# A blocked inverse of 32x32 triangles, and a zeroed tile moved from one engine's start into its loop

**Trace summary.** One profiled execution on the slowest core, in us unless ns is written; L12 is line 12 of the kernel. 1 busy time (PEld: TensorE's weight loads), 2 busy tenths in 40 slices (PEclk: granted clock), 3 DMA queues, 4 the chain that ended last, 5 costly groups with the idle time before them and its releaser, 6 DMA issues.

```text
span 618.8 us, 15935 instructions; the slowest of 8 cores (610.8 to 618.8 us)
## 1 busy us (share of the span) xinstructions
PE 517.4 (84%) x6122; PEld 395.2 (64%) x6122; DVE 455.1 (74%) x988; ACT 382.9 (62%) x764; POOL 330.3 (53%) x301
## 2 busy tenths in 40 slices
PE   0983444769989989899898999989989899898975
PEld 0773431446867768677677676766867668676753
DVE  3399893785679768897778877788778787787612
ACT  2232223244686677876877768777687776876643
POOL 3170232865784655746656566565676555655500
PEclk9975555567889999999999999999999999999997
DMA  7731001432032562336624346234462330633400
GB/s 157 244 99 42 3 2 31 172 111 66 36 94 70 175 158 74 105 70 153 164 65 120 77 128 193 61 99 100 116 192 75 93 104 6 180 86 95 113 1 8
DMA packets 25371, 60.96 MB, mean 99 GB/s; under 512 B 3920, under 2 KB 7248, under 8 KB 24528
## 3 DMA queue, kind: packets, MB, share of 16 engines
q1 hardware_dynamic: 25296, 59.95, 36.3%
HBM read 47.09 MB, written 12.85 MB: 97 GB/s over the span
## 4 chain that ended last, share of the span: by engine, by line
PE 52%; DVE 12%; issue 8%; ACT 7%; POOL 4%; ACTq 0%; POOLq 0%; DVEq 0%
PE bank L1694 13%; PE bank L1795 7%; PE bank L1822 7%; PE bank L1756 7%; PE bank L1812 4%; PE bank L1779 4%; PE bank L1733 3%; PE bank L1871 3%; DVE rot_a L1426 3%; DVE rot_b L1432 2%; PE bank L1751 2%; PE bank L1766 2%; ACT kT L1213 2%; ACT v L1223 2%; POOL qk L1072 1%
## 5 line engine op out<-in xcount | busy, mean ns | idle before, releaser
L1082 POOL TENSOR_TENSOR qk<-qk,rn 128x512 f32<-128x512 f32 x96 | 101.5, 1067 | 72.7 <-DVE rn L1457 71.6
L1072 POOL TENSOR_TENSOR qk<-rot_a,rot_b 128x512 f32<-128x512 f32 x96 | 122.6, 1281 | 30.8 <-DVE rot_b L1432 21.5
L1091 POOL TENSOR_TENSOR pr<-pr,prec 128x512 f32<-128x512 f32 x48 | 55.5, 1157 | 78.4 <-DVE prec L1491 78.4
L1426 DVE TENSOR_TENSOR rot_a<-bank,rot 128x512 f32<-128x512 f32 x96 | 66.0, 687 | 31.5 <-PE bank L1694 28.6
L1694 PE MATMUL bank<-w_hi,xs_hi 128*128 128x512 f32 x144 | 69.7, 484 | 12.6 <-DVE xs_lo L1412 10.8
L1193 ACT ACTIVATE sq<-bank 128x512 f32<-128x512 f32 x96 | 57.2, 596 | 30.1 <-DVE rot_b L1432 29.6
L1733 PE MATMUL bank<-ident,qk 128*128 128x128 f32 x384 | 62.0, 286 | 9.9 <-POOL qk L1082 9.4
L1440 DVE TENSOR_REDUCE ss<-sq 128x8 f32<-128x512 f32 x96 | 64.0, 677 | 2.9 <-ACT sq L1193 1.7
L1733 PEld LDWEIGHTS bank<-ident,qk 128*128 128x128 f32 x384 | 44.7, 144 | 32.4 <-POOL qk L1082 20.6
L1432 DVE TENSOR_TENSOR rot_b<-bank,rot 128x512 f32<-128x512 f32 x96 | 65.3, 680 | 0.0
L1213 ACT ACTIVATE kT<-bank 64x512 f32<-64x512 f32 x96 | 56.4, 588 | 12.5 <-PE bank L1733 11.3
(11 more groups left out here) (217 smaller groups left out, 1085.0 us busy)
## 6 DMA issues: line engine op xcount, KB each, us to landing
value_scratch<-v SPq DMA_DIRECT2D x24, 512.0 KB, 3.2
stage<-in_wqkv SPq DMA_DIRECT2D x6, 1536.0 KB, 8.4
vw_first<-value_scratch SPq DMA_DIRECT2D x36, 256.0 KB, 5.0
vw_last<-value_scratch SPq DMA_DIRECT2D x36, 256.0 KB, 5.2
d_band<-in_band SPq DMA_DIRECT2D x8, 512.0 KB, 6.1
wb<-in_wb_all SPq DMA_DIRECT2D x6, 576.0 KB, 7.1
wb<-in_wb_all SPq DMA_DIRECT2D x6, 512.0 KB, 4.6
vw_first<-value_scratch SPq DMA_DIRECT2D x12, 192.0 KB, 4.0
```

The source lines that it names most:

```text
L1072: nc.gpsimd.tensor_tensor(qk[:, c % QK_SLOTS, :], rot_a[:, c % 2, :], rot_b[:, c % 2, :], ALU.add)\
L1082: nc.gpsimd.tensor_tensor(y, y, rn[:, x.q, 8 * c:8 * c + 8].unsqueeze(2).to_broadcast([P, 8, DH]), ALU.mult).then_inc(S["scaled"], 1)
L1091: nc.gpsimd.tensor_tensor(y, y, prec[:, k % 2, :].unsqueeze(2).to_broadcast([P, NPAIR, KEYS]), ALU.mult).then_inc(S["normed"], 1)
L1426: nc.vector.tensor_tensor(rot_a[:, c % 2, :].rearrange("p (h d) -> p h d", h=8), ps_proj[c % 2][:, :].rearrange("p (h d) -> p h d", h=8), ...
```

**Starting point.**

| what | value |
|---|---|
| profiled execution, its own time | 620.6 us |
| its span on the slowest core (6) | 618.8 us; the cores lie from 610.8 to 618.8 us |
| busy share of the span: PE, DVE, ACT, POOL | 84%, 74%, 62%, 53% |
| inversion loop on VectorE, in the trace | 40.2 to 64.4 us (62 instructions) |
| last product of the long convolution on TensorE | ends at 52.6 us |
| end of the mixer's block | 103.7 us |
| first matmul of the transformer's first projection | 110.8 us |
| granted TensorE clock, mean from 40 to 65 us / from 111 to 150 us | 0.51 / 0.66 |

**Task.**

```python
q, k = l2norm(q), l2norm(k)
v, kb = v * beta[..., None], k * beta[..., None]          # then all cut into chunks of c = 32
T = where(strict_lower, -einsum('bhncd,bhnmd->bhncm', kb, k), 0.0)
def body(i, A):
    row = A[..., i, :]
    upd = einsum('bhnc,bhncm->bhnm', row, A)
    return A.at[..., i, :].set(where(arange(c) < i, row + upd, row))
T = fori_loop(1, c, body, T) + eye(c)
u, w = T @ v, T @ kb
# then a scan over the 8 chunks, statistics of four streams, a gate (gelu, softmax), and a projection
```

**Modification.** The 32x32 inverse is built from its two 16x16 diagonal blocks, inverted together in 15 steps, and the off-diagonal block, which TensorE makes with two rounds of 64 small products. Between the rounds ScalarE copies the first result out, and VectorE adds the second into `tT`. The write strength beta now goes through the sigmoid before it is turned. The one memset of `kT` is replaced by four, placed in GpSimd's stream of unit 0 after `scale(x, 1)`; the copies into `kT` wait for their own piece. Left out below are only the two hunks that name semaphores.

```diff
@@ -320,7 +320,6 @@
         kc = sb("d_kc", [P, GT])
         vpad = sb("d_vpad", [P, GS, SPAN + L])
         qk_t = sb("d_qk_t", [P, 2, NB, D])
-        beta = sb("d_beta", [P, NB])
         beta_t = sb("d_beta_t", [P, NB, D])
         sqr = sb("d_sqr", [P, 4 * NB, D])
         n2 = sb("d_n2", [P, 2 * NB])
...
@@ -329,9 +328,14 @@
         vkb = sb("d_vkb", [P, NB, 2 * D])
         na_all = sb("d_na", [P, C, C])
         na = na_all[:, 0:NB, :]
-        na_u = sb("d_na_u", [P, C, C])
-        inv = sb("d_inv", [P, C, C])
-        prod = sb("d_prod", [P, C * C // 4])
+        na_u_flat = sb("d_na_u", [P, C * C + C])
+        inv_flat = sb("d_inv", [P, C * C + C])
+        na_u, inv = (t[:, 0:C * C].rearrange("p (a b) -> p a b", b=C) for t in (na_u_flat, inv_flat))
+        prod = sb("d_prod", [P, 2, C * C // 16])
+        beta_row = sb("d_beta_row", [P, NB, C])
+        na_off = sb("d_na_off", [P, NB, C])
+        inv_n = sb("d_inv_n", [P, C, C // 2])
+        low = sb("d_low", [P, NB, C])
         tT = sb("d_tT", [P, C, C])
         uu = sb("d_uu", [P, NB, D])
         wT = na
...
@@ -378,11 +382,13 @@
             nc.gpsimd.memset(vpad[:, :, :], 0.0).then_inc(S["vpad_zero"], 1)
             nc.gpsimd.memset(stat[:, :, :], 0.0).then_inc(S["vpad_zero"], 1)
             nc.gpsimd.memset(na_all[:, NB:C, :], 0.0).then_inc(S["vpad_zero"], 1)
-
-            pool.wait_ge(S["beta"], 1)
+            nc.gpsimd.memset(na_off[:, :, 0:C // 2], 0.0).then_inc(S["off_zero"], 1)
+            nc.gpsimd.memset(low[:, :, C // 2:C], 0.0).then_inc(S["off_zero"], 1)
+
+            pool.wait_ge(S["beta_ps_turned"], 1)
             pool.wait_ge(S["unit_t"], 2)
             pool.wait_ge(S["turned_qkv"], 3)
-            b3 = beta[:, :].unsqueeze(2).to_broadcast([P, NB, D])
+            b3 = beta_t[:, :, 0:1].to_broadcast([P, NB, D])
             nc.gpsimd.tensor_tensor(vkb[:, :, 0:D], str4[:, 3, :, :], b3, ALU.mult).then_inc(S["vkb"], 1)
             nc.gpsimd.tensor_tensor(vkb[:, :, D:2 * D], qk_t[:, 1, :, :], b3, ALU.mult).then_inc(S["vkb"], 1)
             f.prepare(nc, pool, ident)
...
@@ -438,9 +444,9 @@
 
             def sigmoid_beta():
 
-                act.wait_ge(S["beta_ps_turned"], 1)
-                nc.scalar.activation(beta[:, :].unsqueeze(2), beta_t[:, :, 0:1], ACT.Sigmoid).then_inc(S["beta"], 1)
-
+                act.wait_ge(S["proj"], 4)
+                nc.scalar.activation(beta_row[:, :, :].rearrange("p b i -> p (b i)"), ps[:, 7, :], ACT.Sigmoid)\
+                    .then_inc(S["beta_row"], 1)
                 act.wait_ge(m.loaded, 16 * NLOAD)
                 nc.scalar.activation(hv[:, 0:1], heads[:, 0:1], ACT.Sigmoid).then_inc(S["hv_act"], 1)
                 nc.scalar.activation(hv[:, 4:8], heads[:, 2:6], ACT.Sigmoid).then_inc(S["hv_act"], 1)
...
@@ -458,6 +464,10 @@
                     nc.scalar.activation(uu[:, 8 * k:8 * k + 8, :], ps[:, 4 + k, :].rearrange("p (i e) -> p i e", e=2 * D)[:, :, 0:D],
                                          ACT.Copy).then_inc(S["uu_out"], 1)
 
+                act.wait_ge(S["low_mm"], 1)
+                act.wait_ge(S["off_zero"], 2)
+                nc.scalar.activation(low[:, :, 0:C // 2], ps[:, 2, 0:NB * C // 2].rearrange("p (b j) -> p b j", b=NB), ACT.Copy)\
+                    .then_inc(S["low_out"], 1)
                 u_out(0)
                 u_out(1)
                 square_centred(3, 0)
...
@@ -529,8 +539,8 @@
 
             def turn_beta():
 
-                dve.wait_ge(S["proj"], 4)
-                V.transpose(beta_t[:, :, :].rearrange("p b d -> p (b d)"), ps[:, 7, :])\
+                dve.wait_ge(S["beta_row"], 1)
+                V.transpose(beta_t[:, :, :].rearrange("p b d -> p (b d)"), beta_row[:, :, :].rearrange("p b i -> p (b i)"))\
                     .then_inc(S["beta_ps_turned"], 1)
 
             def turn_v():
...
@@ -546,9 +556,12 @@
                 V.tensor_tensor(na[:, :, :], ps[:, 2, :].rearrange("p (b m) -> p b m", m=C),
                                 below[:, :].unsqueeze(1).to_broadcast([P, NB, C]), ALU.mult).then_inc(S["na"], 1)
                 dve.wait_ge(S["na"], 1)
-                dve.wait_ge(S["beta"], 1)
-                V.tensor_tensor(na[:, :, :], na[:, :, :], beta[:, :].unsqueeze(2).to_broadcast([P, NB, C]), ALU.mult)\
+                dve.wait_ge(S["beta_ps_turned"], 1)
+                V.tensor_tensor(na[:, :, :], na[:, :, :], beta_t[:, :, 0:1].to_broadcast([P, NB, C]), ALU.mult)\
                     .then_inc(S["na"], 1)
+                dve.wait_ge(S["beta_row"], 1)
+                V.scalar_tensor_tensor(na_off[:, :, C // 2:C], ps[:, 2, :].rearrange("p (b m) -> p b m", m=C)[:, :, C // 2:C],
+                                       -1.0, beta_row[:, :, C // 2:C], ALU.mult, ALU.mult).then_inc(S["na_off"], 1)
 
             def scan_and_gate():
                 dve.wait_ge(S["na"], 2)
...
@@ -559,19 +572,27 @@
                 V.memset(inv[:, :, :].rearrange("p a b -> p (a b)")[:, 0:C * C:C + 1], 1.0).then_inc(S["inv_init"], 1)
                 dve.wait_ge(S["inv_init"], 2)
                 dve.wait_ge(S["na_u"], 1)
-                for k in range(C - 1):
-                    n, m = k + 1, C - 1 - k
-                    pr = prod[:, 0:n * m].rearrange("p (a b) -> p a b", a=n)
-                    V.tensor_tensor(pr, na_u[:, k, k + 1:C].unsqueeze(1).to_broadcast([P, n, m]),
-                                    inv[:, 0:n, k].unsqueeze(2).to_broadcast([P, n, m]), ALU.mult).then_inc(S["inv_steps"], 1)
+                B = C // 2
+                by_block = lambda t: t[:, :].rearrange("p (g s) -> p g s", g=2)
+                for k in range(B - 1):
+                    n, m = k + 1, B - 1 - k
+                    pr = prod[:, :, 0:n * m].rearrange("p g (a b) -> p g a b", a=n)
+                    rest = by_block(inv_flat)[:, :, 0:B * C].rearrange("p g (a b) -> p g a b", b=C)[:, :, 0:n, k + 1:B]
+                    V.tensor_tensor(pr, by_block(na_u_flat)[:, :, k * (C + 1) + 1:k * (C + 1) + 1 + m].unsqueeze(2).to_broadcast([P, 2, n, m]),
+                                    by_block(inv_flat)[:, :, k:k + C * k + 1:C].unsqueeze(3).to_broadcast([P, 2, n, m]), ALU.mult)\
+                        .then_inc(S["inv_steps"], 1)
                     dve.wait_ge(S["inv_steps"], 2 * k + 1)
-                    V.tensor_tensor(inv[:, 0:n, k + 1:C], inv[:, 0:n, k + 1:C], pr, ALU.add).then_inc(S["inv_steps"], 1)
+                    V.tensor_tensor(rest, rest, pr, ALU.add).then_inc(S["inv_steps"], 1)
                     dve.wait_ge(S["inv_steps"], 2 * k + 2)
+                V.transpose(inv_n[:, :, :].rearrange("p b j -> p j b"), inv[:, 0:B, :]).then_inc(S["inv_n"], 1)
                 V.transpose(tT[:, :, :].rearrange("p b c -> p c b"), inv[:, :, :].rearrange("p j i -> p i j"))\
                     .then_inc(S["tT"], 1)
                 dve.wait_ge(S["pe_blocks"], 1)
                 V.tensor_tensor(atT[:, :, :], ps[:, 3, :].rearrange("p (b m) -> p b m", m=C),
                                 upto[:, :].unsqueeze(1).to_broadcast([P, NB, C]), ALU.mult).then_inc(S["at_out"], 1)
+                dve.wait_ge(S["corner_mm"], 1)
+                V.tensor_tensor(tT[:, 0:NB, C // 2:C], tT[:, 0:NB, C // 2:C],
+                                ps[:, 2, NB * C // 2:NB * C].rearrange("p (b i) -> p b i", b=NB), ALU.add).then_inc(S["corner"], 1)
 
                 head_values()
 
...
@@ -802,7 +823,7 @@
                 if c == 0:
                     pe.wait_ge(S["silu"], 3)
                 else:
-                    pe.wait_ge(S["beta_ps_turned"], 1)
+                    pe.wait_ge(S["beta_row"], 1)
                 T.matmul(ps[:, 6 + c, :], w1a[:, c * P:(c + 1) * P], stateT[:, :, :].rearrange("p a t -> p (a t)"),
                          start=True, stop=False)
 
...
@@ -833,8 +854,24 @@
                     if part == 1:
                         mm.then_inc(S["od"], 1)
 
+                def corner(first, lhs, rhs, sem):
+
+                    for b in range(NB):
+                        for h in range(H):
+                            mm = T.matmul(ps[h * D:(h + 1) * D, 2, first + b * C // 2:first + (b + 1) * C // 2], lhs(h * D, b), rhs(h * D, b),
+                                          start=True, stop=True)
+                    mm.then_inc(S[sem], 1)
+
+                B = C // 2
                 pe.wait_ge(S["na"], 1)
+                pe.wait_ge(S["na_off"], 1)
+                pe.wait_ge(S["off_zero"], 1)
+                pe.wait_ge(S["inv_n"], 1)
+                corner(0, lambda r, b: na_off[r:r + B, b, :], lambda r, b: inv_n[r:r + B, b, :], "low_mm")
                 pe.wait_ge(S["tT"], 1)
+                pe.wait_ge(S["low_out"], 1)
+                corner(NB * B, lambda r, b: low[r:r + D, b, :], lambda r, b: tT[r:r + D, b, B:C], "corner_mm")
+                pe.wait_ge(S["corner"], 1)
                 pe.wait_ge(S["vkb"], 2)
                 for n in range(L // C):
                     blocks_uw(n)
...
@@ -1055,7 +1092,13 @@
 
         @block.gpsimd
```

(22 more changed lines are left out.)

**After the run.** Change in run time: -0.64%.

The changed kernel takes 613.0 us (median of 4 runs, 611.59 to 613.15) and the kernel before 616.48 us beside it (615.28 to 617.1). The ratio is 0.9936 with a 95% interval of 0.9914 to 0.9958: 0.4 to 0.9% faster. The forecast was 610.0 us, range 606.5 to 613.5.

What follows compares the result with a forecast made beforehand. Up to about 146 us the kernel was taken as a chain of latencies, not throughput, so savings there move the end one for one: 7.4 + 3.0 - 4.2 = 6.2 us gained, 610.0 us, range 606.5 to 613.5.

Steps and rivals of the forecast that it cites:

- The loop becomes 15 us shorter: Inversion loop on VectorE: 30 instructions, about 8.7 us with gaps, ending near 49.5 us, 15 us sooner.
- The inverse is worth 7.4 us: Products with vkb, behind the corner products on TensorE: start near 59.2 us instead of 66.70, a gain of 7.4 us.
- The corner: TensorE's off-diagonal products from near 53.7 us: rounds of 2.2 us each, copy 0.4, addition 0.4, some handoffs.
- the last copy: ScalarE's copy of the long convolution into the streams, at 53.62 us; the corner's copy stands behind it.
- the small scaling gives back 3.0 us: Start of the transformer, VectorE: scaling takes 3.20 us beside the memset, neighbours 0.2; about 3.0 us go with the memset.
- The pieces cost all of their 4.2 us: Four zeroing pieces on GpSimd ahead of its fifth addition: VectorE's seventh rotation already waits there, so all 4.2 us charged.
- TensorE's clock: Can fall in the added stall; allowed for only in the range, with no term in the sum.

**Why the prediction was right in direction, and where its sum was too large.**

The main cause of the measured outcome: the blocked inverse lets the products that need it start 6.0 us sooner (66.1 to 60.1 us, medians of the cores), and it alone brings the kernel from 617.57 to 612.01 us. The move of the key tile's zeroing works against it: put alone into the kernel before, it makes it slower, 618.72 us (ratio 1.0006 to 1.0063). The forecast was a gain of 6.2 us and the medians moved by 3.5, to 613.0 us, 0.5 us inside the slow end of the range: the direction and the mechanism were right, and the sum was too large. In what follows the small scaling is VectorE's multiplication of 64 numbers per partition (`g_probs`) that ran beside the key tile's memset, and the seventh rotation is the VectorE instruction that waits for GpSimd's fifth addition, the one behind the four pieces.

- **The loop becomes 15 us shorter, but only half of that counts.** Right. On the slowest core the loop ended at 50.4 us, where about 49.5 was forecast (its 30 instructions took 9.5 us, not 8.7), and TensorE could not start on the corner before ScalarE had copied the last band of the long convolution out, at 55.2 us. With the loop delayed by 2.4 us the products started 0.2 us later relative to that copy, and the time stayed at 613.1 us.
- **The inverse is worth 7.4 us.** This term was mis-sized: 6.0 measured. (Its own two ends, 66.70 and 59.2, differ by 7.5.) The corner came out nearly as priced, 5.77 us from the last copy to the products where the sum had 5.6, but in part by luck: on the slowest core its two rounds were busy for 1.90 and 2.15 us, not 2.2 each, and the second lost 0.63 us more in a break that the sum did not have. The 1.4 us taken as the price of a round at full clock had been measured at a granted clock of 0.81. The error lies in the two ends of the term, which were taken from one core of one execution. That core's products started at 66.70 us before, 0.6 later than the median core's, and the last copy, forecast unchanged at 53.6, starts at 54.2 in the median after. The change is not what moved it: with the old inverse and the four pieces alone it started at 55.0. Before, that copy had over 10 us to spare; now it sets the start, and it lies between 51.9 and 55.4 us on the eight cores.
- **Without the memset the small scaling gives back 3.0 us.** Right: 3.20 us became 0.25, and the stretch it stands in became 2.94 us shorter (5.84 to 2.90). The Trainium skill's "Advanced Engine Details and Errata" (VectorE Performance Modes, Mode Summary) says that VectorE's second SBUF port is shared with GpSimd and that GpSimd's instructions and VectorE's two-port ones block each other. The trace agrees in that one of the two VectorE instructions beside the memset was held, and adds the size: this 0.25 us instruction ended with the memset, 3.2 us after its start, while a transposition beside the same memset kept its 0.71 us.
- **The pieces cost all of their 4.2 us.** Right in mechanism and nearly in size: the seventh rotation comes 4.0 us later (17.91 to 21.89). With the two pieces for the second half of the keys moved four instructions on in GpSimd's stream, 1.8 us of it came back and the kernel took 610.71 us.
- **What the sum did not have: TensorE's clock behind the new stall.** The prediction named the clock only as a reason for the range. From the second group of norms to the first row maximum of the attention scores the median core takes 7.88 us instead of 6.95.

Busy times and granted clock of core 3 in steps of 2 us, before, around the first score products. After the length of the step come the busy times of PE, PEld, DVE, ACT and POOL with their counts, then the granted clock, and last the DMA's share and rate:

```profile
135.98:137.98 2.00, 2.00 (x11) 2.00 (x10) 1.97 (x4) 0.03 (x1) 1.90 (x2) 0.50 0.32 66
137.98:139.98 2.00, 1.85 (x20) 1.27 (x22) 0.99 (x4) 0.81 (x3) 0.86 (x1) 0.68 0.99 243
139.98:141.98 2.00, 2.00 (x65) 1.42 (x53) 1.15 (x2) 0.78 (x2) 2.00 (x3) 1.00 0.99 207
```

The same core and stretch after, 5.33 us earlier, and ahead of it the step that lies in the new stall:

```profile
120.65:122.65 2.00, 0.01 (x1) 0.01 (x1) 0.96 (x2) 0.00 (x0) 2.00 (x3) 1.00 0.17 66
...
130.65:132.65 2.00, 2.00 (x11) 2.00 (x11) 1.97 (x4) 0.03 (x1) 1.91 (x2) 0.50 0.11 21
132.65:134.65 2.00, 1.92 (x8) 1.10 (x7) 0.99 (x4) 0.65 (x3) 0.86 (x1) 0.50 0.66 92
134.65:136.65 2.00, 2.00 (x34) 1.47 (x33) 0.00 (x0) 0.94 (x2) 2.00 (x3) 0.54 0.94 228
```

TensorE has almost nothing to do from 120.65 to 122.65 us while GpSimd is busy for the full 2.00 us, and from 130.65 us on the granted clock is 0.50, 0.50 and 0.54 where it was 0.50, 0.68 and 1.00 before: TensorE runs longer at half clock (1.2 GHz). So the first 32 score products of this core take 1.92 us instead of 1.08, as its TensorE timelines show, before the change and after:

```profile
139.69 1.08 PE L1756 MATMUL bank<-kT,qT 128*32 128x128 f32 x32
```

```profile
134.72 1.92 PE L1805 MATMUL bank<-kT,qT 128*32 128x128 f32 x32
```

Five of the eight cores pay this after the change (7.8 to 8.1 us for the stretch), three do not (6.5 to 6.7). Two did before. With the pieces alone five of eight paid it, with the inverse alone none took more than 7.6 us. In the profiles of the six kernels, 48 cores in all, the mean granted clock of the 3 us ahead of the first row maximum is 0.50 to 0.63 on the 18 cores whose stretch is longer than 7.5 us, and 0.70 to 1.00 on the other 30. Of the 18, 14 are among the 24 cores that zero all four pieces ahead of the fifth addition, and 4 among the 24 that do not. The Trainium skill's "TensorE: Matmul & The Clock Gate" (What's actually happening) describes the clock as gated by how busy the array has been; the trace agrees in that, on five of the eight cores, the half clock lasts longer behind the added idle stretch. So the rows tie the loss to the clock; that the added stall is what keeps the clock low rests on the counts, and no run isolates it.

The terms at the median core: 6.0 for the inverse, 2.9 for the scaling, less 4.0 for the pieces and 0.9 for the clock, make 4.0; the first row maximum came 4.7 us sooner and the span is 5.4 us shorter. The remaining 0.7 and 1.4 us were not traced to the change. Drift of that size is in all kernels: from the products to the small scaling the cores take between 36.0 and 38.7 us, and two cores of the profile before (618.8 and 617.8 us) had a mean granted clock of 0.81 in the 20 us from 10 us behind the first row maximum, where the others had 1.00, and took 476.6 and 477.6 us from the first row maximum to the end instead of 471.0. The metric takes the slowest of the eight cores in each run, and moved by 3.5 us (2.6 to 5.3 by the interval of the ratio).

**What to carry to other kernels.**

When the longest wait of a stage is cut, ask first what stands next in that engine's own order: here 15 us of VectorE work were worth 6, and the new bound was a chain of loads and copies that had had 10 us to spare. Work that is moved away from a start must be put behind the instruction that others wait for: 4 us of zeroing ahead of a critical addition cost more than they had cost at the start, and the 1.8 us of it that moved four instructions on, into an idle stretch, cost 0.6 there. In a change of two parts, run each alone; this one is a gain of some 5 us with a loss of 1 to 2 us inside it.

**What the runs showed of the hardware beyond what was expected.**

- A short GpSimd memset beside a small VectorE instruction costs as the long one did: 0.79 us instead of 0.17 for a scaling of 16 columns, with the two pieces moved.
- Three equal VectorE memsets in a row that wait for each other start 1.19 us apart for 0.91 us of work.
- The second corner round breaks off after its first 19 of 128 matmul records and goes on after an idle time of 0.3 to 1.0 us, on all eight cores, with nothing to wait for that the profile shows. The products behind it, which ran unbroken before the change, break off after their first 19 records too, for 0.3 to 0.8 us; from one break to the next it is 128 records. The cause stays open.
